# Denominators in four column tiles and another order of work on five engines of a fused attention and FFN block

### Which function is being tuned?

```python
def norm(a): return (a - mean(a)) / sqrt(var(a) + 1e-5)

h = norm(x)
q = elu(h @ Wq.T) + 1                     # per head: 16 columns
k = elu(h @ Wk.T) + 1
v = h @ Wv.T
kv = cumsum_over_tokens(outer(k, v))
out = einsum('blhd,blhde->blhe', q, kv)
denom = clip(einsum('blhd,blhd->blh', q, cumsum_over_tokens(k)), 1e-6, None)
x1 = x + norm((out / denom[..., None]) @ Wo.T)

def absmean(W):                           # entries -1, 0, 1
    Ws = W / (mean(abs(W)) + 1e-6)
    return sign(Ws) * minimum(round(abs(Ws)), 1)

f = gelu(norm(x1) @ absmean(W_fc).T)      # erf form
f = norm(f) * ln_w + ln_b
y = x1 + norm(f @ absmean(W_proj).T)
```

### What was edited?

The denominators of a block come out as a [128, 256] array in one PSUM bank, heads on partitions (each head four times), in four column tiles of 32 partitions, one for each half of the tokens and of the heads. They were [128 tokens, 16 heads] for each of the four tiles. The floor and the reciprocal work on that array, and one matmul per head half with a constant of zeros and ones (`head_rows`) spreads a tile's inverses over the channels; the ScalarE copies that widened the inverses (`den_wide`) and the transposes behind them are gone. In the first block k is projected ahead of q, the first tokens' k is turned before the scores, and w_o is loaded ahead of w_fc. ScalarE copies den_rows and x1T_hi ahead of `square_sum`. VectorE runs `sum_k(0)`, `normalise_y`, `ffn_variance` and the later parts of the weights' thresholds behind oT or behind the ln2 moments, and the next layer norm of x ahead of the centring from the second tile on. GpSimd takes ln2 ahead of the state sums and `add_residual` behind them.

```diff
--- before.py
+++ after.py
@@ -106,9 +106,9 @@
         k_sum = sb("k_sum", [P, BPB, KH, BLK])
         raw = sb("raw", [P, 2, 2 * KH, SUB])
         qk_sum = sb("qk_sum", [P, KH, BLK])
-        den = sb("den", [P, TB, H])
-        den_inv = sb("den_inv", [P, TB, H])
-        den_wide = sb("den_wide", [P, BPB, TB, D])
+        den = sb("den", [P, BLK // 2])
+        den_inv = sb("den_inv", [P, BLK // 2])
+        head_rows = sb("head_rows", [P, KH, P])
         den_rows = sb("den_rows", [P, KH, P])
         v_pad = sb("v_pad", [P, BPB, TB, H, 2 * HD])
         k_tok = sb("k_tok", [P, BPB, TB, D])
...
@@ -250,13 +251,13 @@
 
             for r in range(0, TB, 2):
                 sp.dma_start(x_all[:, r], x_blocks[0, 0, :, r]).then_inc(first_x_loaded[r], 16)
-            for m in (1, 0, 2):
+            for m in range(3):
                 part = slice(m * D, (m + 1) * D)
                 sp.dma_start(kqv_nat[:, :, part], w_kqv_t[:, part].rearrange("(a p) d -> p a d", p=P)).then_inc(kqv_loaded[m], 16)
             sp.dma_start(x_all[:, TB:2 * TB], x_blocks[0, 1]).then_inc(x_loaded[1], 16)
+            sp.dma_start(w_oT[:], w_o_t.rearrange("(a p) d -> p a d", p=P)).then_inc(o_loaded, 16)
             sp.dma_start(fc_nat.rearrange("p (a f) -> p a f", a=KH),
                          w_fc_t.rearrange("(a p) f -> p a f", p=P)).then_inc(fc_loaded, 16)
-            sp.dma_start(w_oT[:], w_o_t.rearrange("(a p) d -> p a d", p=P)).then_inc(o_loaded, 16)
             sp.dma_start(proj_nat.rearrange("p (c d) -> p c d", c=FC),
                          w_proj_t.rearrange("(c p) d -> p c d", p=P)).then_inc(proj_loaded, 16)
             sp.dma_start(ln_b_sb[:], ln_b_cols).then_inc(ln_loaded, 16)
@@ -359,7 +360,7 @@
                         inv_std("ln3", T)
                     if T >= 3:
                         inv_std("fin", T - 2)
-                        add_residual(T - 3)
+                    inv_std("ln2", T + 1)
                     if T >= 2:
                         ffn_inv_std(T - 2)
                     if t < TPB - 1:
@@ -368,7 +369,8 @@
                         pl.tensor_tensor(state[:, 0], state[:, 1], state_add[:, 1], ALU.add).then_inc(state_mid, 1)
                         reached(pool, state_mid, batch * (TPB - 1) + t + 1)
                         pl.tensor_tensor(state[:, 1], state[:, 0], state_add[:, 0], ALU.add).then_inc(state_ready, 1)
-                    inv_std("ln2", T + 1)
+                    if T >= 3:
+                        add_residual(T - 3)
                     if first and t == 1:
 
                         pool.wait_ge(tern_ready, 4)
@@ -452,15 +454,6 @@
 
                 reached(act, k_tok_done, blk * 2 + (pair + 1))
                 copy(k_tok[:, b, 2 * pair:2 * pair + 2].rearrange("p r d -> p (r d)"), bank).then_inc(k_tok_ready, 1)
-
-            def widen_den(blk, b, rest):
-
-
-                reached(act, den_inv_ready, blk + 1)
-                tiles = slice(1, TB) if rest else slice(0, 1)
-                copy(den_wide[:, b, tiles].rearrange("p r (h c) -> p (r h) c", c=HD),
-                     den_inv[:, tiles].rearrange("p r h -> p (r h)").unsqueeze(2).to_broadcast(
-                         [P, (TB - 1) * H if rest else H, HD])).then_inc(den_wide_ready, 1)
 
             def raw_out(T):
 
...
@@ -539,7 +532,7 @@
                                        accum_out=w_o_mean[:, a:a + 1])
                 op.then_inc(w_o_mean_ready, 1)
 
-            for i, (m, bank) in enumerate(((2, bank_s[0]), (3, bank_s[1]), (0, bank_s[2]), (1, bank_x[0]))):
+            for i, (m, bank) in enumerate(((0, bank_s[0]), (1, bank_s[1]), (2, bank_s[2]), (3, bank_x[0]))):
                 reached(act, kq_done, i + 1)
                 op = sc.activation(kq_neg[:, m], bank, ACT.Exp)
                 if i % KH == KH - 1:
@@ -548,12 +541,13 @@
 
             act.wait_ge(v_pad_clear, 1)
             v_out(0, bank_x[1], 0, 0)
+            v_out(1, bank_g1, 0, 0)
+            k_tok_out(0, bank_g0, 0, 0)
             act.wait_ge(q_ready, 1)
             for e in range(2):
                 op = sc.activation(q_par[:, 1, :, :, e], qT[:, 0, 1].rearrange("p (r s t) -> p r s t", r=TB, s=2), ACT.Copy,
                                    scale=parity[:, e:e + 1])
             op.then_inc(q_par_rest, 1)
-            v_out(1, bank_g1, 0, 0)
 
             def one_batch(batch, first, last):
                 for t, T in slots(batch):
@@ -561,28 +555,19 @@
                     front, early = has_front(t, last), first and t < TB
                     blk, b = g + 1, (g + 1) % BPB
                     raw_out(T)
-                    if r == 0 and T:
-                        widen_den(g, g % BPB, False)
                     if T >= 2:
                         gelu_half(0, T - 2)
                         gelu_half(1, T - 2)
-                    if r == 0 and T:
-                        widen_den(g, g % BPB, True)
-                    if T >= 2:
-                        square_sum(T - 2)
                     if first and t == 0:
-                        k_tok_out(0, bank_x[1], 0, 0)
-                        k_tok_out(1, bank_g1, 0, 0)
-                        act.wait_ge(k_ready, 1)
+                        k_tok_out(1, bank_x[0], 0, 0)
                         w_o_means()
-                        abs_sums(0, fc_nat, fc_loaded, w_projT[:].rearrange("p c d -> p (c d)"))
-                        widen_den(0, 0, False)
-                        widen_den(0, 0, True)
                     reached(act, den_spread, T + 1)
                     reached(act, oT_ready, T)
                     copy(den_rows[:].rearrange("p a t -> p (a t)"), bank_g1[:, D:D + KH * P]).then_inc(den_rows_ready, 1)
                     if T:
                         x1T_hi_out(T - 1)
+                    if T >= 2:
+                        square_sum(T - 2)
                     if early:
                         if r == 1:
                             kq_out_exp(0, bank_g0, blk)
...
@@ -670,6 +656,12 @@
             for s in range(2):
                 op = ve_.tensor_copy(causal_sub[s * SUB:(s + 1) * SUB], causal[s * SUB:(s + 1) * SUB, s * SUB:(s + 1) * SUB])
             op.then_inc(causal_sub_ready, 1)
+            for s in range(2):
+                own = slice(s * SUB, (s + 1) * SUB)
+                op = ve_.tensor_copy(head_rows[own].rearrange("p a (h c) -> p a h c", c=HD),
+                                     ident[own, own].rearrange("p (a h f) -> p a h f", a=KH, f=4)[:, :, :, 0].unsqueeze(3)
+                                     .to_broadcast([SUB, KH, HH, HD]))
+            op.then_inc(head_rows_ready, 1)
             dve.wait_ge(consts_ready, 2)
             ve_.tensor_copy(pair_block[:].rearrange("p (e c) -> p e c", e=2),
                             parity[:].unsqueeze(2).to_broadcast([P, 2, HD])).then_inc(pair_block_ready, 1)
@@ -734,13 +726,11 @@
             def den_floor(bank, blk):
 
                 reached(dve, den_done, blk + 1)
-                ve_.tensor_scalar(den[:].rearrange("p r h -> p (r h)"), bank[:, 0:TB * H], DEN_FLOOR, None,
-                                  ALU.max).then_inc(den_read, 1)
+                ve_.tensor_scalar(den[:], bank[:, 0:BLK // 2], DEN_FLOOR, None, ALU.max).then_inc(den_read, 1)
 
             def den_invert(blk):
 
                 reached(dve, den_read, blk + 1)
-                reached(dve, den_wide_ready, 2 * blk)
                 ve_.reciprocal(den_inv[:], den[:]).then_inc(den_inv_ready, 1)
 
             def split_xnT(h, bank, blk):
...
@@ -894,6 +884,12 @@
             proj_flat = w_projT[:].rearrange("p c d -> p (c d)")
             dve.wait_ge(kq_exp, 1)
             dve.wait_ge(kq_halved, KH)
+            ve_.scalar_tensor_tensor(kT[:, 0], kq_neg[:, 0:KH], 1.0, kq_pos[:, 0:KH],
+                                     ALU.min, ALU.add).then_inc(k_ready, 1)
+            sum_k(0, 0, 0)
+            sum_k(1, 0, 0)
+            dve.wait_ge(kq_exp, 2)
+            dve.wait_ge(kq_halved, 2 * KH)
             ve_.scalar_tensor_tensor(qT[:, 0], kq_neg[:, KH:2 * KH], 1.0, kq_pos[:, KH:2 * KH],
                                      ALU.min, ALU.add).then_inc(q_ready, 1)
             dve.wait_ge(consts_ready, 2)
@@ -902,17 +898,9 @@
                 op = ve_.tensor_scalar(q_par[:, 0, :, :, e], qT[:, 0, 0].rearrange("p (r s t) -> p r s t", r=TB, s=2),
                                        parity[:, e:e + 1], None, ALU.mult)
             op.then_inc(q_par_ready, 1)
-            for pair in range(2):
-                first_normalised(1, pair)
-            dve.wait_ge(kq_exp, 2)
-            dve.wait_ge(kq_halved, 2 * KH)
-            ve_.scalar_tensor_tensor(kT[:, 0], kq_neg[:, 0:KH], 1.0, kq_pos[:, 0:KH],
-                                     ALU.min, ALU.add).then_inc(k_ready, 1)
-            sum_k(0, 0, 0)
-            sum_k(1, 0, 0)
+            multiply_qk(0, 0)
             mask(0)
-            multiply_qk(0, 0)
-            read_kv(state[:, 1], bank_g0[:, 0:KH * 2 * HD].rearrange("p (a c) -> p a c", a=KH), 1)
```

(111 more changed lines are left out.)

### What does the profiler show before the change?

The page is one execution under the profiler, slowest core; times in us unless marked ns, Lnnn a source line. Parts: engine busy times, 40 slices in busy tenths (PEclk is TensorE's granted clock), DMA queues, the critical chain, the costliest instruction groups (busy, mean ns, idle before and its releaser), DMA issues.

```text
span 255.3 us, 9496 instructions; the slowest of 8 cores (253.5 to 255.3 us)
## 1 busy us (share of the span) xinstructions
PE 214.1 (84%) x3478; PEld 177.6 (70%) x3478; DVE 180.8 (71%) x419; ACT 142.2 (56%) x293; POOL 112.8 (44%) x211
## 2 busy tenths in 40 slices
PE   0598787989797999997988999996959898998980
PEld 0477666758676888886867787975848687776760
DVE  6749478762978766677896756579675678777774
ACT  2448453368449194878076665795371825535560
POOL 4220335462275335454573444453634464563233
PEclk9999655799999799999799999998897999999997
DMA  5994000000000000000000000000000000000001
GB/s 137 279 339 150 4 3 4 0 3 4 3 0 23 3 25 4 23 3 5 19 4 24 0 26 0 24 3 23 3 23 4 3 23 23 3 24 23 1 23 42
DMA packets 7197, 8.48 MB, mean 33 GB/s; under 512 B 624, under 2 KB 6768, under 8 KB 7152
## 3 DMA queue, kind: packets, MB, share of 16 engines
q1 hardware_dynamic: 6864, 7.61, 9.6%
q10 hardware_dynamic: 288, 0.26, 0.4%
HBM read 5.77 MB, written 2.10 MB: 31 GB/s over the span
## 4 chain that ended last, share of the span: by engine, by line
PE 49%; ACT 15%; issue 14%; DVE 13%; POOL 3%; DVEq 2%; DMA 1%; ACTq 1%; POOLq 0%
PE ps L1080 9%; PE ps L1218 8%; PE ps L1178 6%; PE ps L1401 5%; ACT hid_u L482 4%; PE ps L1118 4%; PE ps L1258 3%; PE ps L1282 2%; PE ps L1207 2%; PE ps L1272 2%; PE ps L1066 2%; DVE oT L982 1%; DMA x_all<-x 1%; DVE uT L840 1%; ACT hid_sq L507 1%
## 5 line engine op out<-in xcount | busy, mean ns | idle before, releaser
L1218 PE MATMUL ps<-w_projT,uT 128*128 128x256 f32 x240 | 36.6, 309 | 0.6 <-ACT uT L394 0.6
L1218 PEld LDWEIGHTS ps<-w_projT,uT 128*128 128x128 f32 x240 | 33.8, 214 | 1.6 <-issue 1.3
L330 POOL TENSOR_TENSOR ffn_rstd<-ffn_ve,minus_half 128x1 f32<-128x1 f32 x16 | 13.8, 865 | 37.3 <-DVE ffn_ve L846 37.3
L312 POOL TENSOR_TENSOR ln_ve<-ln_mv,eps_col 128x1 f32<-128x1 f32 x40 | 13.0, 324 | 38.6 <-DVE ln_mv L684 38.6
L482 ACT ACTIVATE hid_u<-ps,x_rstd 128x512 f32<-128x512 f32 x30 | 20.6, 689 | 15.3 <-PE ps L1178 14.6
L394 ACT ACTIVATE raw<-ps 128x512 f32<-128x512 f32 x16 | 9.5, 595 | 32.6 <-PE ps L1258 32.6
L1401 PE MATMUL ps<-w_oT,oT 128*128 128x256 f32 x64 | 18.6, 416 | 10.6 <-DVE oT L982 10.5
L354 POOL TENSOR_TENSOR probs<-raw,causal_sub 128x512 f32<-128x512 f32 x16 | 20.6, 1290 | 7.5 <-ACT raw L394 7.5
L833 DVE SCALAR_TENSOR_TENSOR hid_u<-hid_u,hid_neg_mean,ln_w_rows 128x512 f32<-128x512 f32 x30 | 21.3, 748 | 1.7 <-DVE hid_neg_mean L825 0.3
L840 DVE TENSOR_TENSOR uT<-ps,uT 128x512 fp32r<-128x512 f32 x30 | 19.3, 681 | 3.9 <-ACT uT L394 3.8
L1178 PE MATMUL ps<-w_fcT,x1T_hi 128*128 128x512 f32 x64 | 21.7, 421 | 0.0
(11 more groups left out here) (162 smaller groups left out, 527.8 us busy)
## 6 DMA issues: line engine op xcount, KB each, us to landing
out<-out_sb SPq DMA_DIRECT2D x16, 128.0 KB, 1.7
x_all<-x SPq DMA_DIRECT2D x3, 512.0 KB, 9.6
hid_u<-w_fc_t SPq DMA_DIRECT2D x1, 1024.0 KB, 11.7
v_pad<-w_proj_t SPq DMA_DIRECT2D x1, 1024.0 KB, 14.6
k_tok<-w_kqv_t SPq DMA_DIRECT2D x3, 256.0 KB, 5.7
ln_w_rows<-ln_w SPq DMA_DIRECT2D x1, 512.0 KB, 8.5
x_all<-x SPq DMA_DIRECT2D x2, 128.0 KB, 3.4
x_all<-x ACTq DMA_DIRECT2D x2, 128.0 KB, 3.8
```

What stands on the lines that cost most here:

```text
L1218: op = te.matmul(y_out(n), uT_of(n, i)[:, c * P:(c + 1) * P], w_projT[:, c], start=i == 0 and c == 0, stop=i == 1 and c == FC - 1)
```

### What were the times without the change?

| | |
|---|---|
| median of the runs | 258.26 us |
| lowest | 256.52 us |
| profiled execution, own time | 256.93 us |
| its span, slowest core | 255.3 us |
| spans of the 8 cores | 253.5 to 255.3 us |
| TensorE matmul busy | 214.1 us (84%) |
| VectorE busy | 180.8 us (71%) |
| ScalarE busy | 142.2 us (56%) |
| GpSimd busy | 112.8 us (44%) |
| chain that ended last, TensorE / ScalarE / issue / VectorE | 49% / 15% / 14% / 13% |

### What was predicted before the run?

TensorE was taken to bound the kernel between first and last tiles, VectorE and the half TensorE clock the first tiles. 4.1 + 2.5 + 1 + 0.3 - 1.2 = 6.7 us less: 252.0 us, between 247.5 and 257.5.

### What happened to the run time?

Change in run time: +1.5%.

| | before | after |
|---|---|---|
| median of the runs | 257.95 us | 261.14 us |
| ratio, 95% interval | | 1.0147 (1.012 to 1.0173) |
| span of the slowest core | 255.3 us | 259.5 us |
| TensorE matmul busy | 214.1 us | 211.2 us |
| VectorE busy | 180.8 us | 189.2 us |

The account below looks back on a forecast made before the run.

Parts of the forecast that it names:

- the order of work in the first tile: First tile: denominators save about 2.4 us, weight thresholds moved behind oT give nearly all back; net 0.3 us less.
- the new denominators: Later three blocks: eight instructions of 256 columns at 0.55 us a block instead of 1.92; about 4.1 us less.
- all other orders together: ScalarE's copies ahead of the square, counted 2.5 us less, and the ln2 and GpSimd orders, perhaps 1 us less.
- four column tiles overlap: Denominators on TensorE: side by side 0.55 us a block; without overlap 2.2 us, the strongest way to about 263 us.
- The reciprocal: VectorE, each block: near 2 us instead of 0.55, 1.4 us more; 1.2 us charged in all, most under the projections.
- The new ScalarE order: Late tiles: with the square behind the copies oT starts about 0.4 us earlier; 4 us over ten tiles, 2.5 counted.
- The orders of ln2 and of the sums: The ln2 and GpSimd orders: perhaps 1 us less where TensorE starves.

### Why was the prediction wrong?

The forecast was 6.7 us less, 252 us; 261.1 us were measured against 258.0 before, a ratio of 1.0147 (1.012 to 1.0173). Two steps failed: the order of work in the first tile cost more than was charged, and the new denominators cost time where a gain was forecast.

**The main cause of the measured slowdown is the order of work in the first tile.** The prediction said that what the quicker first denominators save and what the moved weight thresholds cost cancel to 0.3 us less. In fact the first x1 was written at 45.5 us instead of 40.8. With the first ln1 moments of the next tokens put back ahead of the first tile the ratio fell to 1.0018 (0.9983 to 1.0052), and with the thresholds of w_fc back ahead of oT as well to 0.9929 (0.9902 to 0.9955). Together that is 2.2%, some 5.6 us: without these two moves the rest of the change is a gain of 0.7%.

Two mechanisms make up the loss in the first tile, and both could be read from the diff beside the profile:

- A list of an engine is a queue. The change put two short VectorE instructions (0.42 and 0.18 us, the ln1 moments) behind the wide reciprocal of 1.75 us and four normalising passes. Their reader on GpSimd, the ln1 inverse deviation, stands ahead of the mask in GpSimd's own list, so the mask waited too: it began at 33.4 us instead of 28.9, TensorE waited 2.81 us for it and VectorE 3.75 us for TensorE. The prediction followed the moved passes on VectorE and never asked who reads the moments. With them put back the mask began at 28.4 us.
- Work that filled a wait was moved behind it. The threshold passes of 0.75 and 1.28 us had run while VectorE would have waited for the numerators and for the output projection. Behind those they cost their whole length, and the 2.06 us of waiting for the projection stood bare. With the passes put back the first x1 came at 39.0 us.

**The step that missed by most is the new denominators.** The ratios give this estimate, which takes the parts to add up, as no run tests: the denominators alone 3.9 us more (forecast, with the first block, 5.3 us less), the two moves in the first tile 5.6 us more (forecast 2.1 us more), all other orders together 5.7 us less (forecast 3.5 us less).

**The denominators were forecast as a net gain of 2.9 us in the later blocks (4.1 less for TensorE, 1.2 more for VectorE's reciprocals); alone they made the kernel 1.5% slower,** ratio 1.015 (1.0114 to 1.0185). The part that was argued at length was right: four column tiles overlap, and the eight instructions took 0.67 us a block at full clock, where 0.55 was estimated and 1.92 was the time before. The Trainium skill, TensorEngine Tiling (Array Packing), Key Properties, says that tiles can execute in parallel, and the trace agrees: at the rate of the output projection, four instructions of 256 columns in 1.10 us, eight would have taken 2.2 us.

One term was missing from the sum altogether: the price of spreading the inverses. The transposes that turned the inverses were replaced by matmuls of as many columns, and I gave that the price zero. On the chain it was 0.22 us a tile before and 0.64 us after, since each plain fp32 matmul shows as two instructions and a transpose as one. Sixteen tiles at 0.42 us would make 6.7 us, which is an upper bound: with the denominators alone changed the spread stands on the chain of the slowest core eight times, 6.8 us in all, where the transposes stood seven times with 2.2 us, and late tiles took 9.74 us each against 9.73 us before. With the inverses held as fp32r, so that a spread is two instructions and not four, the same kernel fell to a ratio of 0.9901 (0.9819 to 0.9983). The Trainium skill, FP8 and Floating Point Precision, TensorE Precision Notes, tells of four passes through the array for true fp32; no run here shows passes as such, only the halved number of instructions and the shorter chain. That run also lacks a stop of TensorE of 1.16 to 1.76 us near 225 us, which seven of eight cores had with plain fp32 inverses and for which the profile shows no cause, so how much of the gain is the spread's own length stays open.

**The reciprocal was sized well, its effect not settled.** It took 1.75 us where about 2 was estimated, four times. The step that failed is its overlap: the prediction had most of it under the projections. With the denominators alone changed, the split of the next block's xnT stood behind it in VectorE's list, and TensorE waited 1.23 to 1.30 us for that split at two block boundaries, on every core; that alone takes back the 1.25 us that a block's denominators save. The changed kernel has the split ahead of the reciprocal, and none of its cores has this wait. A second reciprocal added to the kernel before gave a ratio of 1.0158 (0.9939 to 1.0377), which tells little; its median core took 3.6 us more. The 1.2 us charged for it may be too low by up to 2.4 us; what the changed kernel pays for it was not run.

**The new ScalarE order was right, with 2.1 us for the 2.5 us forecast.** The prediction counted 2.5 us for taking the den_rows and x1T_hi copies ahead of the square. With the old order put back into the changed kernel the ratio rose from 1.0147 to 1.0228 (1.021 to 1.0247), some 2.1 us, and TensorE waited 0.59 us for oT again. A late tile takes 9.17 us with it and 9.73 without, though the one after it took 10.58 us with it, with a stop of TensorE of 1.50 us in it for which no cause is shown.

**The orders of ln2 and of the sums, counted as 1 us, were not run alone.** The kernel with the first tile's two moves put back (0.9929) and the one with the denominators alone (1.015) differ by all the other orders, some 5.7 us; taking off the 2.1 us of ScalarE's order leaves an estimate of 3.6 us. The split of xnT ahead of the reciprocal, which the prediction didn't name, is among them and removes the waits of some 1.3 us; how the rest divides is not shown. In the trace the ln2 inverse deviation of the third tile took 1.27 us beside a running k_sum scan, where it took 0.55 us before, when it came later; so a part of the gain may have been lost as it was made. That this is contention with VectorE is argued from the two timelines and not tested. The way in which k is projected ahead of q was not run alone either.

### What carries over to other kernels?

When an instruction is moved in one engine's list, ask for each of its readers what stands behind that reader in its own list: a wait of a short norm on GpSimd held back a mask, and that the numerators, 3.3 us in all. Work that fills a wait is free where it is and costs its whole length behind it, so look at the idle time on both sides before a pass is moved. And when a stage is made cheaper by changing its layout, price what turns the new layout back, and look at what stands behind the step that got longer: 1.25 us saved in a block met 0.42 us more in each tile whose spread was on the chain, and a wait of 1.3 us for a split that stood behind the reciprocal. Last, before a difference of a per cent or two is put down to one stage, compare the cores: here seven of eight had a stop of over 1 us without a cause in the profile, and the eighth was the fastest.

### What did the runs show of the hardware?

- A transpose of 128x128 in fp32 is one matmul instruction and two of them took 0.22 us on the chain; a plain fp32 matmul of 64 rows by 128 columns is two instructions, and two such matmuls took 0.64 us. In fp32r two such matmuls were two instructions and took 0.36 us.
- The reciprocal's time grows with the elements a row: 553 ns for 64 a row and 1753 ns for 256, or 6.25 ns for each further one ((1753 - 553) / 192).
- A GpSimd power of one element a row took 0.55 us or 1.27 us, the longer one while VectorE ran a scan over 512 elements. That the scan is the reason was not tested.
- TensorE stopped for 1.07 to 1.57 us among the 64x32 matmuls of the state near 187 us, on all eight cores of the kernel before, and waited there for nothing that the profile shows. With the denominators alone changed seven cores had a second such stop near 225 us, of 1.16 to 1.76 us.
